# Edge stage of a graph network: the gathers of node rows paced two in flight in place of fours with a pause

## The chip, the cores and the metric

The kernel runs on one core of one Trainium2 chip. The metric is the device time of one execution in microseconds; the median of several runs counts.

## The reference

Two graph layers and two mixtures of experts follow one another on 8192 nodes of 128 values. The change lies in the second of the four parts, whose expert gates come from an attention over an edge list. Cut to what matters, for the normed rows `x` (8192 x 128):

```python
h = (x_flat @ W_gat).reshape(M, HEADS, NUM_EXPERTS)          # 4 heads, 4 experts
a_src = (h * att_src).sum(-1)
a_dst = (h * att_dst).sum(-1)
e = leaky_relu(a_src[src] + a_dst[dst], negative_slope=0.2)   # one per edge and head
ee = exp(e - segment_max(e, dst)[dst])
alpha = ee / (segment_sum(ee, dst)[dst] + 1e-16)
agg = segment_sum(h[src] * alpha[:, :, None], dst).reshape(M, 16) + b_gat
scores = layernorm(agg).reshape(M, HEADS, NUM_EXPERTS).mean(1)
# the two best of four experts, weighted by their softmax:
out = out + g[..., None] * (gelu(x @ W1[ei] + b1[ei]) @ W2[ei] + b2[ei])   # for each expert ei
```

For every edge a row of its source (`h` and `a_src`) has to be fetched by index: that is the gather. The sum runs over edges with the same target.

## The kernel before

Earlier stages sort the edges by target: the nodes are cut into 64 tiles of 128, and each tile has as many records (target's place in its tile, source row) as its edges, in rounds of 128 records a tile. A record that stands for no edge is a filler, with a target that matches no node and with source row 0 (L717). The table `tab` in HBM has one row of 24 numbers (96 bytes) a node.

`edge_gates` (L936) is the edge stage. It goes through the records in rounds, here 5 (the number is read from the data), and in a round through 4 groups (`RG`) of 16 tiles (`CK`), so 20 groups and 320 gathers of 128 rows each. Each group g of the four has buffers of its own: `RC[g]` for the records, `GT[g]` for the gathered rows, `OH[g]` for one-hots. The engines run loops of their own, tied by semaphores:

- SP loads the records of a group again (`load`, L1086 to L1089, 16 KB) when VectorE has read the buffer (`gt_read`).
- POOL (L1126 to L1139) waits for a free buffer and for the records (L1130, L1132) and then issues the 16 gathers `c` of a group, one indirect DMA of 128 rows each. Before `c` = 4, 8 and 12 it waits until all gathers of the group issued so far have landed (L1135, L1136; `PACE` = 4). The first four of a group aren't held, so the last four of a group and the first four of the next go out in a row. `sem_inc(passed, 1)` behind each wait is a counter that nobody waits for.
- VectorE, for each group: reads the looked-up target terms (L1225), waits for all 16 gathers (L1230), forms the scores z (L1232 to L1235), builds the next group's one-hots (L1156), waits for ScalarE's exponential, multiplies it into the gathered rows (L1242), after which the buffer is free, splits the product into three bf16 parts, and adds up what TensorE returns (L1165, L1166).
- ScalarE and TensorE: in rounds 1 to 4 each group also carries a sixteenth of the four experts' network (512 nodes): TensorE's L1344, L1352 and L1355, ScalarE's Gelu (L1297), copy and store of 256 KB an expert (L1304, L1307). Between them lie the turned one-hots (L1366, L1286), the lookup (L1374), the exponential of the scores (L1291) and the scatter by one-hots (L1384). The exponential needs a table of its own, so a table load stands ahead of it and another behind. The order is written out by hand. Round 5 has no experts.

The stages behind (`nodes` and the later parts) start when this one has ended.

Of the kernel before, what the change touches and what calls it, by code (L numbers as in the profile page):

```python
# [935 lines left out]
def edge_gates(nc, ident, rec, tab, tab_out, rows, ctl, repeat, b_gat, ln_gamma, ln_beta, G, XT, W1, b1, W2, b2, y, YB, y_in):  # L936
# [12 lines left out]
    CK = 16  # L949
    RG = T // CK  # L950
# [6 lines left out]
    NB2 = 3  # L957
    LEAD = NG // RG
    HK = CK // 2
    PACE = 4  # L960
    a_src, a_dst = rows[:, :, HE:HE + NH], rows[:, :, HE + NH:TW]
    assert HID == K * P and K == 2 and NE == 4 and RG == 4 and LEAD == 4
    with Phase(nc, "gat") as ph:
# [9 lines left out]
        RC = [ph.sbuf(f"RC{k}", [P, CK, 2], I32) for k in range(RG)]  # L973
        rc_in = [ph.sem(f"rc_in{k}") for k in range(RG)]
        with Phase(nc, "pre") as pp:
# [7 lines left out]
            with nc.Block() as block:  # L983
                @block.sync
                def _(sp):
                    sp.dma_start(RC[0][:], rv[:, 0:CK, :]).then_inc(rc_in[0], 16)
# [37 lines left out]
        with Phase(nc, "edges") as pr:  # L1024
# [38 lines left out]
            dve_step, node_ok, node_exp, passed, counted, last_in, id_ok = pr.sems(  # L1063
                "dve_step", "node_ok", "node_exp", "passed", "counted", "last_in", "id_ok")
            w_in, b2_clear, b2_in, b2_ok, h_ok, hid_ok, y_ok, y_used = pr.sems(
                "w_in", "b2_clear", "b2_in", "b2_ok", "h_ok", "hid_ok", "y_ok", "y_used")
            y_out = [pr.sem(f"y_out{e}") for e in range(NE)]
            gt_in = [pr.sem(f"gt_in{k}") for k in range(RG)]
            START, IN_CHUNK, AHEAD, AT_END = 11, 20, 13, 12
            far = 1 << 21  # L1070

            def rounds_of(eng):
                return eng.value_load(ctl[0:1, 1:2], min_val=LEAD + 1, max_val=MOST)

            def levels_of(eng):
                return eng.value_load(levels[0:1, 0:1], min_val=1, max_val=MOST_LEVELS)
# [6 lines left out]
            with nc.Block() as block:  # L1083
# [35 lines left out]
                @block.gpsimd  # L1119
                def _(pool):  # L1120
                    nc.gpsimd.iota(node_no[:], pattern=[[1, P]], base=0, channel_multiplier=0,  # L1121
                                   allow_small_or_imprecise_dtypes=True).then_inc(counted, 1)
                    pool.wait_ge(tab_out, 16)
                    rounds = rounds_of(pool)
                    n = levels_of(pool)
                    with pool.Fori(0, n) as l:  # L1126
                        off = begin(pool, l)
                        with pool.Fori(0, rounds) as r:
                            for g in range(RG):
                                pool.wait_ge(gt_read, (off + r) * RG + g + 1)  # L1130
                                pool.sem_inc(passed, 1)
                                pool.wait_ge(rc_in[g], (off + r) * 16 + 16)  # L1132
                                pool.sem_inc(passed, 1)
                                for c in range(CK):
                                    if c and c % PACE == 0:  # L1135
                                        pool.wait_ge(gt_in[g], (off + r) * (16 * CK) + 16 * c)  # L1136
                                        pool.sem_inc(passed, 1)
                                    pool.indirect_dma_start(GT[g][:, c, :], None, tab,  # L1138
                                                            bass.IndirectOffsetOnAxis(ap=RC[g][:, c, 1:2], axis=0)).then_inc(gt_in[g], 16)  # L1139

                @block.vector
                def _(dve):
# [51 lines left out]
                    with dve.Fori(0, n) as l:  # L1194
                        off = begin(dve, l)
# [22 lines left out]
                        with dve.Fori(0, rounds) as r:  # L1218
                            step = LoopSteps(dve, dve_step, START + AHEAD + (off + r) * (RG * IN_CHUNK) + l * (AHEAD + AT_END))
                            now = step.now  # L1220
                            for g in range(RG):
                                k = (off + r) * RG + g
# [4 lines left out]
                                now(nc.vector.tensor_tensor(lim[:], adv[:], among(ext[:, 0:NH], CK), ALU.add))  # L1227
                                now(nc.vector.scalar_tensor_tensor(out=most[:], in0=lim[:], scalar=0.2, in1=lim[:], op0=ALU.mult, op1=ALU.max))
                                now(nc.vector.tensor_scalar(most[:], most[:], shift[:], None, ALU.subtract))
                                dve.wait_ge(gt_in[g], (off + r) * (16 * CK) + 16 * CK)  # L1230
                                dve.sem_inc(passed, 1)
                                now(nc.vector.tensor_tensor(lg[:], GT[g][:, :, HE:HE + NH], adv[:], ALU.add))  # L1232
                                now(nc.vector.scalar_tensor_tensor(out=z[:], in0=lg[:], scalar=0.2, in1=lg[:], op0=ALU.mult, op1=ALU.max))
                                now(nc.vector.tensor_tensor(z[:], z[:], most[:], ALU.subtract))
# [231 lines left out]
class LoopSteps:  # L1466
# [10 lines left out]
    def now(self, ins):  # L1477

        self.eng.wait_ge(self.sem, self(ins))
# [1414 lines left out]
```

## Time and profile before

| what | us |
|---|---|
| median of 3 runs (3789.74 to 3795.51) | 3791.26 |
| the profiled execution | 3795.8 |
| its span, first to last instruction | 3794.2 |
| the edge stage in it, about 1862 to 2462 | 600 |
| POOL's gathers in it (L1138), busy | 326.8 |
| 320 gathers, median of one on POOL | 0.952 |

All times in rows are microseconds from the span's start unless marked ns. POOL's 0.95 us is the time in which it writes what the DMA engines are to do; the rows move afterwards, and the semaphore tells of their landing. "Idle before" is the time that the engine stood still ahead of an instruction, with what ended it. SPq and ACTq are the DMA issues of SyncE and ScalarE, which aren't busy time.

### The profile page before, as it was taken

How to read it: one execution, taken by the hardware profiler on the slowest of the kernel's cores; microseconds unless marked ns; L12 is line 12 of the kernel's file. 1: busy time of each engine (PE TensorE's matmuls, PEld its weight loads, DVE VectorE, ACT ScalarE, POOL GpSimd, SP SyncE). 2: the span in 40 equal slices, each digit the busy share in tenths (PEclk: the TensorE clock that was granted, in tenths of full speed). 3: DMA queues.
4: the chain of work that ended last, by engine and by line, in shares of the span. 5: the costliest groups of instructions: out<-in, count | busy, mean ns of one | idle time of the engine just before them, and what ended most of it. 6: DMA issues, size and time to landing. Idle time of an engine off the chain costs nothing. (4 is left out here: it accounts for less than half of the span.)

```text
span 3794.2 us, 55281 instructions
## 1 busy us (share of the span) xinstructions
PE 2749.4 (72%) x16302; PEld 1672.1 (44%) x16302; DVE 2363.5 (62%) x4497; ACT 1369.4 (36%) x2278; POOL 1079.5 (28%) x1034
## 2 busy tenths in 40 slices
PE   0432126879999999995577775025999999949994
PEld 0432125734444444442445444024555555626662
DVE  9999898678788887878533233387434444443333
ACT  5310100067787787875344443024011000002221
POOL 0000100177777400000255555400011111214442
PEclk9999999989999999997588888555999999979997
DMA  5999891056454544542111111162333333324446
GB/s 199 357 380 410 308 411 67 9 184 211 164 202 160 193 180 181 203 161 85 26 42 46 43 41 40 6 216 84 102 106 104 106 106 108 108 68 128 127 125 190
DMA packets 233149, 567.75 MB, mean 150 GB/s; under 512 B 52065, under 2 KB 93384, under 8 KB 224446
## 3 DMA queue, kind: packets, MB, share of 16 engines
q1 hardware_dynamic: 145318, 375.39, 28.8%
q10 hardware_dynamic: 56152, 163.80, 11.5%
q0 software_dynamic: 31552, 27.13, 3.2%
q8 instruction: 46, 0.75, 0.1%
q14 instruction: 81, 0.66, 0.1%
HBM read 442.65 MB, written 125.39 MB: 150 GB/s over the span
## 5 line engine op out<-in xcount | busy, mean ns | idle before, releaser
L1781 PE MATMUL at_out<-at_pt,top_H 128*128 128x512 f32 x2048 | 931.0, 601 | 34.7 <-ACT at_agg L1633 30.0
L1623 ACT ACTIVATE at_rl<-at_qrow,at_less,at_steep 128x512 f32<-128x512 f32 x1024 | 742.2, 803 | 87.6 <-DVE at_pt L1709 41.7
L1709 DVE SCALAR_TENSOR_TENSOR at_pt<-at_rl,at_turned 128x1024 f32<-128x1024 f32 x512 | 626.1, 1223 | 155.4 <-PE at_out L1781 80.3
L1998 PE MATMUL at_out<-at_parts,at_a 128*128 128x387 bf16 x4096 | 687.7, 328 | 22.7 <-DVE at_parts L2071 15.7
L1781 PEld LDWEIGHTS at_out<-at_pt,top_H 128*128 128x128 f32 x2048 | 372.7, 190 | 438.5 <-issue 397.9
L1998 PEld LDWEIGHTS at_out<-at_parts,at_a 128*128 128x128 fp8e4 x4096 | 399.5, 98 | 297.9 <-issue 28.0
L896 POOL DMA_INDIRECT rec<-at_part x304 | 389.8, 1282 | 105.0 <-issue 89.7
L1138 POOL DMA_INDIRECT edges_GT<-tab,gat_RC x320 | 326.8, 1021 | 259.9 <-DMA edges_GT<-tab,gat_RC 163.0
L1946 POOL DMA_INDIRECT slots<-at_Y,at_dest x128 | 123.4, 964 | 643.5 <-DVEq L2176 607.5
L645 PE MATMUL pack_bp<-top_weights,sort_recs 128*128 128x8 bf16 x1696 | 75.8, 170 | 234.2 <-DMA sort_recs<-in_adj_dram 234.2
L2449 PE MATMUL ex_hp<-ex_XS,ex_WB 128*128 128x512 f32 (+1 forms) x472 | 217.5, 597 | 1.5 <-DMA ex_WB<-wts 1.5
L2555 POOL DMA_INDIRECT y<-ex_YS,ex_to x156 | 153.5, 984 | 199.5 <-DVE ex_YS L2536 162.0
L1344 PE MATMUL edges_hp<-top_H,edges_up 128*128 x256 | 163.8, 774 | 52.1 <-issue 33.7
L2033 ACT ACTIVATE at_small<-at_small 128x4 f32<-128x4 f32 x16 | 3.3, 205 | 536.8 <-DVEq L2129 536.8
L2515 DVE TENSOR_TENSOR ex_HH<-ex_SU,ex_hp 128x512 f32<-128x512 f32 (+1 forms) x118 | 80.9, 686 | 162.3 <-ACT ex_SU L2493 135.2
L645 PEld LDWEIGHTS pack_bp<-top_weights,sort_recs 128*128 128x128 fp8e4 x1696 | 61.7, 106 | 249.5 <-DMA sort_recs<-in_adj_dram 141.7
L1121 POOL IOTA edges_node_no<- 128x128 f32 x1 | 0.2, 239 | 573.9 <-POOLq L60 573.9
L2493 ACT ACTIVATE ex_SU<-ex_hp 128x512 f32<-128x512 f32 (+1 forms) x118 | 70.3, 596 | 235.0 <-PE ex_hp L2449 186.9
L1355 PEld LDWEIGHTS edges_yp<-edges_down,f_YB 128*128 128x128 f32 x1024 | 141.7, 213 | 23.3 <-issue 20.2
L1700 DVE TENSOR_SCALAR at_turned<-at_packed 128x512 uint16<-128x512 uint16 x520 | 147.7, 285 | 0.0
L863 PE MATMUL bucket_histc<-bucket_OFC,bucket_OPC 128*128 128x64 bf16 x896 | 119.9, 303 | 28.3 <-DVE bucket_OPC L914 28.3
L1355 PE MATMUL edges_yp<-edges_down,f_YB 128*128 128x128 f32 x1024 | 139.0, 294 | 0.0
(543 smaller groups left out, 3577.8 us busy)
## 6 DMA issues: line engine op xcount, KB each, us to landing
sort_recs<-in_adj_dram SPq DMA_DIRECT2D x212, 512.0 KB, 8.9
at_adj<-in_adj_dram SPq DMA_DIRECT2D x192, 512.0 KB
adjT<-at_turned ACTq DMA_DIRECT2D x64, 1024.0 KB
at_a<-adjT SPq DMA_DIRECT2D x128, 512.0 KB
bucket_raw<-in_adj_dram ACTq DMA_DIRECT2D x120, 512.0 KB, 10.2
ex_WB<-wts SPq DMA_DIRECT2D x42, 533.0 KB
y<-f_YB ACTq DMA_DIRECT2D x64, 256.0 KB
f_YB<-y SPq DMA_DIRECT2D x16, 1024.0 KB, 11.0
```

The costliest lines, as they stand in the source:

```text
L645: ins = nc.tensor.matmul(BP[:, u % 2, o:o + WORDS // 4], raw_bits[s % NR][:, k * P:(k + 1) * P, 0], weights[:], start=True, stop=True)
L896: pool.indirect_dma_start(rec, bass.IndirectOffsetOnAxis(ap=part[h][:, c, 2:3], axis=0), part[h][:, c, 0:2], None, bounds_check=LAST, oob_ ...
L1138: pool.indirect_dma_start(GT[g][:, c, :], None, tab, bass.IndirectOffsetOnAxis(ap=RC[g][:, c, 1:2], axis=0)).then_inc(gt_in[g], 16)
L1344: nc.tensor.matmul(HP[:, k, :], up[:, e, k * P:(k + 1) * P], XT[:, bass.ds(slab[0] * GQ, GQ), :], start=True, stop=True).then_inc(h_ok, 1)
L1355: ins = nc.tensor.matmul(YP[:, q * D:(q + 1) * D], HH[e % 2][k][:, q * P:(q + 1) * P], down[:, e, k, :], start=False, stop=(q == GQ - 1 an ...
L1623: ins = nc.scalar.activation(RL[v % NBUF][:, k, :], qrow[:], ACT.Relu, bias=less[:], scale=steep[:, u:u + 1])
L1700: ins = nc.vector.tensor_scalar(planes[m % 2][:, :, :, b, :], PK[:, m * JP:(m + 1) * JP, :].rearrange("p j (t w) -> p j t w", t=RT), b, 0x ...
L1709: nc.vector.scalar_tensor_tensor(out=PT[v % NBUF][:], in0=RL[v % NBUF][:], scalar=1.0, in1=AT[v // VP % 2][:, 2 * (v % VP):2 * (v % VP) + ...
L1781: ins = nc.tensor.matmul(OUT[:], H[:, u, :], PT[v % NBUF][:, k, :], start=(u == 0), stop=(u == T - 1))
L1998: ins = nc.tensor.matmul(OUT[:, g, x, 0:3 * D1], ones[c % NBUF][:, j, x * P:(x + 1) * P], parts[:, u].rearrange("p k d -> p (k d)"), start ...
L2449: ins = nc.tensor.matmul(HP[0:n, k, s, :], WB[b][:, w:w + n], XS[b][:], start=True, stop=True)
L2555: pool.indirect_dma_start(y, bass.IndirectOffsetOnAxis(ap=to[b][:, q:q + 1], axis=0), YS[b][:, q, :], None, bounds_check=2 * N - 1, oob_is ...
```

## The change

Each buffer gets two semaphores in place of one, and gather c counts up the one of c % 2. From the third gather of a group on, POOL waits before each gather for the landing of the one two places ahead of it; the pauses ahead of c = 4, 8 and 12 go. VectorE waits for both semaphores of a buffer. Nothing else is touched.

```diff
-    PACE = 4
+    FLIGHT = 2
...
-            gt_in = [pr.sem(f"gt_in{k}") for k in range(RG)]
+            gt_in = [[pr.sem(f"gt_in{k}_{f}") for f in range(FLIGHT)] for k in range(RG)]
...
                                 for c in range(CK):
-                                    if c and c % PACE == 0:
-                                        pool.wait_ge(gt_in[g], (off + r) * (16 * CK) + 16 * c)
+                                    if c >= FLIGHT:
+                                        pool.wait_ge(gt_in[g][c % FLIGHT], (off + r) * (16 * CK // FLIGHT) + 16 * (c // FLIGHT))
                                         pool.sem_inc(passed, 1)
                                     pool.indirect_dma_start(GT[g][:, c, :], None, tab,
-                                                            bass.IndirectOffsetOnAxis(ap=RC[g][:, c, 1:2], axis=0)).then_inc(gt_in[g], 16)
+                                                            bass.IndirectOffsetOnAxis(ap=RC[g][:, c, 1:2], axis=0)).then_inc(gt_in[g][c % FLIGHT], 16)
...
-                                dve.wait_ge(gt_in[g], (off + r) * (16 * CK) + 16 * CK)
-                                dve.sem_inc(passed, 1)
+                                for f in range(FLIGHT):
+                                    dve.wait_ge(gt_in[g][f], (off + r) * (16 * CK // FLIGHT) + 16 * CK // FLIGHT)
+                                    dve.sem_inc(passed, 1)
```

## Rows read from the trace of the kernel before

**Rows 1.** Windows of the stage: busy us by engine (count), clock, DMA share, GB/s

```profile
core 0: us, PE busy (x) PEld busy (x) DVE busy (x) ACT busy (x) POOL busy (x), PEclk, DMA share, GB/s
1893.00:2326.00 433.00, 310.37 (x1939) 211.34 (x1940) 134.63 (x296) 184.28 (x255) 243.24 (x240) 0.84 0.17 43
```

**Rows 2.** Waits of the stage: who for whom, us in total, times, longest

```profile
POOL edges_GT L1138 <- DMA edges_GT<-tab,gat_RC: 163.0, 54, 5.5
...
DVE edges_lg L1232 <- DMA edges_GT<-tab,gat_RC: 85.9, 13, 15.4
...
ACT edges_val L1291 <- DVEq L1236: 54.6, 3, 18.5
...
ACT L1291 <- ACT f_YB L1304: 10.7, 15, 0.7
...
ACT L1291 <- issue: 5.5, 1, 5.5
```

**Rows 3.** Timeline of ScalarE (start, us, what, idle before): groups 2 and 16

```profile
1926.36 1.28 ACT L1291 ACT_TABLE_LOAD   x1 [0.73 <-ACT f_YB L1304]
...
2334.19 1.28 ACT L1291 ACT_TABLE_LOAD   x1 [0.70 <-ACT f_YB L1304]
```

**Rows 4.** Timeline of POOL: first gathers of groups 2 and 17

```profile
1892.91 0.95 POOL L1138 DMA_INDIRECT edges_GT<-tab,gat_RC  x1 [0.30 <-issue]
...
2326.06 0.95 POOL L1138 DMA_INDIRECT edges_GT<-tab,gat_RC  x1 [0.30 <-issue]
```

**Rows 5.** Timeline of POOL and SP's queue: a record load in group 5

```profile
1989.57 0.33 SPq L1089 DMA_DIRECT2D gat_RC<-rec  x1
1989.65 0.95 POOL L1138 DMA_INDIRECT edges_GT<-tab,gat_RC  x1 [0.30 <-issue]
...
1996.08 0.95 POOL L1138 DMA_INDIRECT edges_GT<-tab,gat_RC  x1 [5.48 <-DMA edges_GT<-tab,gat_RC]
```

**Rows 6.** Timeline of POOL: group 2 into 3, then pauses before thirteenth gathers

```profile
1918.54 0.95 POOL L1138 DMA_INDIRECT edges_GT<-tab,gat_RC  x1 [0.30 <-issue]
1919.79 0.95 POOL L1138 DMA_INDIRECT edges_GT<-tab,gat_RC  x1 [0.30 <-issue]
...
1923.57 2.09 POOL L1138 DMA_INDIRECT edges_GT<-tab,gat_RC  x1 [0.30 <-issue]
1927.79 0.95 POOL L1138 DMA_INDIRECT edges_GT<-tab,gat_RC  x1 [2.13 <-DMA edges_GT<-tab,gat_RC]
...
2032.39 0.95 POOL L1138 DMA_INDIRECT edges_GT<-tab,gat_RC  x1 [2.08 <-DMA edges_GT<-tab,gat_RC]
...
2205.20 0.95 POOL L1138 DMA_INDIRECT edges_GT<-tab,gat_RC  x1 [2.18 <-DMA edges_GT<-tab,gat_RC]
...
2234.03 0.95 POOL L1138 DMA_INDIRECT edges_GT<-tab,gat_RC  x1 [2.43 <-DMA edges_GT<-tab,gat_RC]
```

**Rows 7.** Timeline of VectorE in group 2: scores and the next one-hots

```profile
1921.05 0.26 DVE L1232 TENSOR_TENSOR edges_lg<-edges_GT,edges_adv 128x64 f32<-128x64 f32 x1 [4.48 <-DMA edges_GT<-tab,gat_RC]
...
1921.86 0.19 DVE L1235 TENSOR_SCALAR edges_z<-edges_z 128x64 f32<-128x64 f32 x1
...
1922.55 2.29 DVE L1156 TENSOR_TENSOR edges_OH<-edges_node_no,edges_df 128x2048 bf16<-128x2048 f32 x1
```

**Rows 8.** Timeline of POOL and VectorE in round 5

```profile
2415.83 0.95 POOL L1138 DMA_INDIRECT edges_GT<-tab,gat_RC  x1 [0.30 <-issue]
...
2419.08 0.22 DVE L1232 TENSOR_TENSOR edges_lg<-edges_GT,edges_adv 128x64 f32<-128x64 f32 x1 [14.96 <-DMA edges_GT<-tab,gat_RC]
...
2420.59 2.29 DVE L1156 TENSOR_TENSOR edges_OH<-edges_node_no,edges_df 128x2048 bf16<-128x2048 f32 x1
...
2430.43 0.95 POOL L1138 DMA_INDIRECT edges_GT<-tab,gat_RC  x1 [0.30 <-issue]
2434.34 0.95 POOL L1138 DMA_INDIRECT edges_GT<-tab,gat_RC  x1 [2.96 <-DMA edges_GT<-tab,gat_RC]
...
2445.79 0.95 POOL L1138 DMA_INDIRECT edges_GT<-tab,gat_RC  x1 [0.30 <-issue]
2449.44 0.23 DVE L1232 TENSOR_TENSOR edges_lg<-edges_GT,edges_adv 128x64 f32<-128x64 f32 x1 [15.39 <-DMA edges_GT<-tab,gat_RC]
```

**Rows 9.** Timeline of POOL: two pauses before ninth gathers, groups 9 and 17

```profile
2111.77 0.95 POOL L1138 DMA_INDIRECT edges_GT<-tab,gat_RC  x1 [3.69 <-DMA edges_GT<-tab,gat_RC]
...
2342.96 0.95 POOL L1138 DMA_INDIRECT edges_GT<-tab,gat_RC  x1 [4.46 <-DMA edges_GT<-tab,gat_RC]
```

## The prediction

> **What bounds the kernel now.** The diff touches the edge stage alone, so I read that: windows first, then the waits, then timelines of one engine at a time. By the windows no engine is full there: POOL is busy 243 of 433 us in rounds 1 to 4 [rows 1]. So some chain of waits sets it, and the list of waits names the candidates. POOL waits 163 us in 54 pieces for its own gathers, VectorE 86 us for gathers, but ScalarE waits for VectorE's scores only 3 times, all of them in round 5; before that the table load ahead of its exponential never stands still for longer than 0.7 us but in the first group [rows 2].
>
> Hence two streams run side by side. The experts' chain (TensorE and ScalarE) takes (2334.19 - 1926.36) / 14 = 29.13 us a group [rows 3]. POOL takes (2326.06 - 1892.91) / 15 = 28.88 us a group [rows 4]. The two are equal because a load of records ties POOL to the experts: it is issued when VectorE has read a buffer, which is after the exponential, and a gather issued 0.08 us after it is followed only 6.43 us later [rows 5]. An undisturbed gather at the end of a four is followed 0.95 + 2.18 = 3.13 us after its start [rows 6]. This repeats: in 14 of those 15 groups the pause ahead of the ninth gather is longer than the group's other two. Scores are ready 4.3 us before ScalarE turns to them (1922.05 against 1926.36) [rows 3, 7], so rounds 1 to 4 forgive a late gather a little. Round 5 has no experts: VectorE waits 15 us a group for gathers [rows 8], and POOL's last gather ends the stage. What counts is when POOL has issued all 320.
>
> **The change, part by part.** POOL's body of a group goes from 3 waits to 14. Gathers c = 0 and 1 of a group still go at once, 1.26 us apart; each later one goes when the one two places ahead has landed. Behind each new wait on POOL lie only later gathers; who waits for those is VectorE at L1230, then ScalarE at L1289, and SP's next record load. No DMA is added or moved.
>
> *The pauses.* Before: four gathers take 3 x 1.26 + 3.13 = 6.91, three times, and the last four 5.04, in all 25.77 us. After: a pair takes 3.13, since its second gather starts 1.26 after the first and is ready before the pair's turn ends; seven pairs and 2.52 for the pair that the next group follows without a wait: 24.43 us. That is a gain of 1.34 us a group. The pauses ahead of thirteenth gathers show 2.08 to 2.43 of idle time, 2.18 in the middle [rows 6], so a pair is 3.03 to 3.38.
>
> The Trainium skill prices this otherwise: its page DMA: Bandwidth & Descriptors, section Anatomy of one DMA — SWDGE (gpsimd) path, puts a gpsimd DMA at about 2.0 us plus its bytes over 436e3 a microsecond. For 12 KB that is an estimate of 2.03 us, under the 2.52 us that POOL needs for two gathers, and no wait would bite; the trace differs, with 3.13 us from the start of a gather to the start of the one that waited for it [rows 6]. The sum goes by the trace; what the other would give is rival B.
>
> *The one-hots' hold.* VectorE's is_equal over 2048 elements takes 2.29 us; a gather that starts in it ends 0.82 us after its end (2.09 in place of 0.95) [rows 6, 7]. It starts 4.01 us after the last gather of a group. Today it catches a gather issued in a run of eight and costs 1.14 us in 9 of 15 groups. With two in flight the third gather of a group starts 1.26 + 3.13 = 4.39 after that last one, inside it: it ends at 4.01 + 2.29 + 0.82 = 7.12 in place of 5.34. Cost 1.78 us. Ends: 1.14 as today, 1.9.
>
> *The record load's hold.* Today the pause at the ninth gather shows 5.48 - 2.18 = 3.3 us of it where the gather was issued with the load, 1.5 where the four began earlier [rows 5, 9]. Pauses are 163 us [rows 2] of the 581 from the first gather to the last, so much of a hold can pass unseen; with two in flight some gather's landing is always awaited, so the whole hold counts, wherever it falls. Ends 1.5 and 3.3; I take 3.0, near the row in which one gather alone was held.
>
> *The experts' stores.* Four 256 KB stores a group pass; in today's pauses they show as 2.43 against 2.18 [rows 6]. Three of the four fall outside the record load's hold: 0.3 us a group, ends 0 and 0.75.
>
> *Extra sequencer work.* 11 more waits and increments on POOL a group, one on VectorE. At each group's start POOL already passes two met waits and two increments, and the gather starts 0.30 us after the one before, as any other [rows 4]: nothing. VectorE's second wait falls after a landing that it awaits anyway: under 0.1 us.
>
> *Rounds 1 to 4.* 24.43 + 1.78 + 3.0 + 0.3 = 29.5 against 28.88: POOL loses 0.63 us a group, 9.5 us over 15. Low end 24.43 + 1.14 + 1.5 = 27.1 (a gain of 27 us), high end 24.43 + 1.9 + 3.3 + 0.75 = 30.4 (23 us lost). The experts hide none of it, because POOL goes into round 5 from where it stands.
>
> *Round 5.* Its records are mostly fillers that point at row 0 (L717), and a gather ahead of a pause is followed 3.91 us after its start [rows 8]; some pauses are 0.15 shorter, so 3.85. A group is 7 x 3.85 + 2.52 = 29.47; three of those and 28.21 to the last start make 116.6. The one-hots' hold is 1.8 (2420.59 is 4.76 after 2415.83; the third gather would start at 5.11, and ends at 7.87 in place of 6.06), four times: 7.2. Two record loads fall in it, which show 4.46 - 2.96 = 1.5 today [rows 8, 9]; at 2.3 each, 4.6. Sum 128.4 against 2445.79 - 2326.06 = 119.7 [rows 4, 8]: 8.7 us lost, ends 2 and 12.
>
> Together 18.2 us lost. The stages behind the edge stage start later and stay as long. The profiled execution took 3795.8 us (span 3794.2), 4.5 over the median 3791.26 and at the top of the three runs; I add to the median: 3809.5, in round numbers 3810 us.
>
> **Rivals.**
> A, faster: the finer pacing wins. If the record load holds two gathers no longer than 1.5 us and the one-hots stay at 1.14, POOL gains 1.8 us a group, gets ahead of the experts, which four buffers allow, and enters round 5 27 us earlier; less 2 there, 3766. It decides at holds that add up to 4.4 us a group: below that POOL is faster than today. For it: 1.34 us a group are truly saved, and one pause shows only 1.5. Against: every landing is now awaited, so holds have nowhere to hide.
> B, much faster, or no pacing at all: the landing two places back is already there when POOL arrives. Then a group takes 16 x 1.26 = 20.2 us, POOL runs up to three groups ahead, round 5 finds its rows landed, and its groups take 2449.44 - 2419.08 - 15.39 = 15.0 us instead of 30.4 [rows 8]: 3 x 15.4 = 46 less, 3745. Against: every undisturbed pause shows 3.03 us or more from start to start [rows 6]. The Trainium skill's 2.0 us (DMA: Bandwidth & Descriptors, the section named above) would lead here; no row of this trace agrees with it.
> C, no change: the one-hots' hold and the record load's overlap (one gather held by both), rounds 1 to 4 stay at 28.9, round 5 loses 6: 3797.
> D, slower still: POOL's loss eats the 4.3 us ahead of ScalarE's exponential by the seventh group, the experts then wait for gathers, the record loads move with them and hit more: 2 us a group and 14 in round 5, 3835.
>
> **How the numbers follow.** Forecast (8 to 31 us lost) 0.66, D 0.06, C 0.15, A 0.09, B 0.04. About 0.2%, 7.6 us, is what a measurement of this kernel tells from no change. Slower is the forecast and D, 0.72; the same C, 0.15; faster A and B, 0.13. The forecast alone spans 3799 to 3822; from 3788 to 3828 it takes in most of C and the near edges of A and D, some 0.8.
>
> **What would show it.** Right: gathers on POOL in pairs, 1.26 and about 1.9 us apart, pauses of about 0.9 us after each pair; one gather of over 2 us near the third of most groups; one pause of 3 to 4 us a group close behind a record load; group starts 29.5 us apart in rounds 1 to 4 and 31 to 34 in round 5; VectorE's wait for gathers up. Wrong: POOL ahead of VectorE in round 4 (A, B), idle times of 0.30 between all gathers (B), group starts 29 us apart and the stage's end where it was (C), or ScalarE's exponential waiting for VectorE in most groups (D).

## The result, and the profile after

The changed kernel takes 3828.57 us (median of 6 runs, 3823.65 to 3833.36), the kernel before 3790.50 on the same chip (6 runs): a ratio of 1.0099, 95% interval [1.0086, 1.0112], or 38 us more. Slower was forecast, but 18 us of it. The profiled execution took 3834.07 us, its span 3832.4.

The window of the same fifteen groups as in [rows 1], in the changed kernel:

```profile
1899.30:2347.83 448.53, 316.93 (x1980) 214.41 (x1980) 135.17 (x300) 185.97 (x258) 256.09 (x240) 0.82 0.17 42
```

The fifteen groups take 448.5 us instead of 433.2. POOL's 240 gathers are busy for 256.1 us in place of 243.2, since more of them are stretched. The waits of the stage, against [rows 2]:

```profile
DVE edges_lg L1233 <- DMA edges_GT<-tab,gat_RC: 217.8, 20, 20.6
...
POOL edges_GT L1138 <- DMA edges_GT<-tab,gat_RC: 150.4, 89, 4.7
...
ACT edges_val L1292 <- DVEq L1237: 82.0, 4, 23.7
ACT L1292 <- issue: 61.8, 12, 8.4
...
ACT L1292 <- DVEq L1237: 21.1, 4, 6.1
```

VectorE now waits for gathers in all 20 groups (13 before), and ScalarE's exponential stands still ahead of its table load in all sixteen groups of rounds 1 to 4: 83 us in 16 pieces, where the kernel before had 0.7 us a group. So the experts' chain now stands still in each group until POOL's rows have landed. POOL's timeline, the end of group 4 and the first gathers of group 5, answers to [rows 4 to 6]:

```profile
1987.54 0.95 POOL L1138 DMA_INDIRECT edges_GT<-tab,gat_RC  x1 [0.95 <-issue]
1988.80 0.95 POOL L1138 DMA_INDIRECT edges_GT<-tab,gat_RC  x1 [0.30 <-issue]
1990.05 0.95 POOL L1138 DMA_INDIRECT edges_GT<-tab,gat_RC  x1 [0.30 <-issue]
1991.31 0.95 POOL L1138 DMA_INDIRECT edges_GT<-tab,gat_RC  x1 [0.30 <-issue]
1993.22 2.72 POOL L1138 DMA_INDIRECT edges_GT<-tab,gat_RC  x1 [0.95 <-issue]
1996.24 0.95 POOL L1138 DMA_INDIRECT edges_GT<-tab,gat_RC  x1 [0.30 <-issue]
1998.05 1.01 POOL L1138 DMA_INDIRECT edges_GT<-tab,gat_RC  x1 [0.86 <-issue]
2002.20 0.95 POOL L1138 DMA_INDIRECT edges_GT<-tab,gat_RC  x1 [3.14 <-DMA edges_GT<-tab,gat_RC]
```

Beside it, in the same kernel, VectorE's one-hots, SyncE's record load and ScalarE's table load:

```profile
1991.97 0.31 DVE L1236 TENSOR_SCALAR edges_z<-edges_z 128x64 f32<-128x64 f32 x1
...
1992.82 2.29 DVE L1156 TENSOR_TENSOR edges_OH<-edges_node_no,edges_df 128x2048 bf16<-128x2048 f32 x1
```

```profile
1996.10 0.33 SPq L1089 DMA_DIRECT2D gat_RC<-rec  x1
```

```profile
1992.45 1.28 ACT L1292 ACT_TABLE_LOAD   x1 [5.91 <-issue]
```

Group 5 begins at 1990.05. Its third gather starts 0.40 us after the one-hots and takes 2.72 us, to 0.83 us behind their end. The load of 1996.10 then holds the sixth gather, which starts 4.15 us after the fifth. Both holds are in each of groups 2 to 16, the second as a step of 4.05 to 4.70 us. ScalarE's table load, which names no releaser, starts 0.17 us after the last operation on the scores (1992.28): it had waited for them.

To see where 38 us went, I cut both spans at the first gather, the group starts and the attention stage (from the last gate on VectorE to the last row sent). A second pair of profiles was taken later in one series (series 4 below).

| stretch, us more than before | forecast | first pair | second pair |
|---|---|---|---|
| ahead of the first gather | 0 | 1.9 | -1.2 |
| first group | 0 | 4.5 (28.15 to 32.61) | 3.6 |
| groups 2 to 16 | 9.5 | 15.4 (28.88 to 29.90 each) | 35.7 (27.17 to 29.54) |
| round 5, first gather to last scores | 8.7 | 9.1 (123.4 to 132.5) | 9.5 |
| attention loop | 0 | 6.4 (771.6 to 778.0) | 1.5 |
| rest | 0 | 0.9 | 0.2 |
| span | 18.2 | 38.2 | 49.3 |

### The profile page after: what moved, and what is told of

Read it like the earlier page. It is cut to its first block and busy times, and to the rows that moved or that the text cites. A ratio compares the mean times of both kernels' runs of the same rounds, so it can differ in the third digit from the quotient of the medians.

```text
span 3832.4 us, 55541 instructions
## 1 busy us (share of the span) xinstructions
PE 2753.9 (72%) x16302; PEld 1671.1 (44%) x16302; DVE 2361.7 (62%) x4497; ACT 1367.9 (36%) x2278; POOL 1085.9 (28%) x1034
## 5 line engine op out<-in xcount | busy, mean ns | idle before, releaser
L1138 POOL DMA_INDIRECT edges_GT<-tab,gat_RC x320 | 340.1, 1063 | 276.0 <-DMA edges_GT<-tab,gat_RC 150.4
L1345 PE MATMUL edges_hp<-top_H,edges_up 128*128 x256 | 173.4, 815 | 113.2 <-ACT f_YB L1298 96.3
```

The lines of the kernel that those rows point to most:

```text
L1138: pool.indirect_dma_start(GT[g][:, c, :], None, tab, bass.IndirectOffsetOnAxis(ap=RC[g][:, c, 1:2], axis=0)).then_inc(gt_in[g][c % FLIGHT] ...
L1345: nc.tensor.matmul(HP[:, k, :], up[:, e, k * P:(k + 1) * P], XT[:, bass.ds(slab[0] * GQ, GQ), :], start=True, stop=True).then_inc(h_ok, 1)
```

## The experiments

Five series; the kernels of one share a chip and the runs of the kernel before. Its median moved from series to series (3795.9, 3776.2, 3772.5, 3768.8, 3795.0), which in the end turned out to be part of the answer (series 1 and 2 are on the same chip), so every ratio is to before in the same series. "Group" is the mean period of POOL's groups 2 to 16.

| series, kernel | median us | ratio to before [95%] | group | stage |
|---|---|---|---|---|
| 1 after_noload | 3767.9 | 0.9926 [0.9909, 0.9943] | 26.87 | 542.0 |
| 1 before_noload | 3761.3 | 0.9906 [0.9889, 0.9922] | 26.98 | 543.3 |
| 1 fours_twosem | 3803.5 | 1.0022 [1.0007, 1.0037] | 29.05 | 586.9 |
| 1 flight4 | 3943.1 | 1.0404 [1.0343, 1.0465] | 34.93 | 717.7 |
| 2 eights | 3795.7 | 1.0046 [1.0015, 1.0078] | 28.50 | 597.6 |
| 2 fours_all | 3842.7 | 1.0178 [1.0150, 1.0207] | 31.30 | 633.4 |
| 2 before_pairs | 3774.4 | 0.9997 [0.9982, 1.0013] | 28.08 | 572.4 |
| 2 after_pairs | 3797.2 | 1.0058 [1.0041, 1.0075] | 28.50 | 590.1 |
| 3 before_timed | 3768.3 | 0.9986 [0.9971, 1.0001] | 27.18 | 556.2 |
| 3 before_poolload | 3784.8 | 1.0036 [1.0023, 1.0049] | 28.45 | 580.2 |
| 3 before_sems | 3774.5 | 1.0004 [0.9988, 1.0020] | 27.79 | 569.0 |
| 3 after_first | 3825.9 | 1.0140 [1.0115, 1.0165] | 30.32 | 619.1 |
| 4 after_again | 3814.7 | 1.0116 [1.0096, 1.0137] | 29.54 | 607.2 |
| 4 after_timed | 3807.6 | 1.0092 [1.0072, 1.0113] | 29.02 | 600.9 |
| 4 before_late | 3768.9 | 0.9994 [0.9982, 1.0007] | 27.45 | 563.3 |
| 4 before_again | 3763.3 (one) | | 27.17 | 558.3 |
| 5 before_shift | 3797.1 | 1.0008 [0.9992, 1.0024] | 28.61 | 577.7 |
| 5 shift_timed | 3770.0 | 0.9929 [0.9905, 0.9952] | 27.19 | 555.0 |

(The stage runs from the first gather to the last scores; 584.7 and 613.6 in the first profiles of before and after.)

**Is it the record load? after_noload and before_noload.** Both load each buffer's records once, and count the semaphore up where a reload was. The reloads are left out, so every round works on the first round's records, and round 5 has no fillers.

```diff
+                    for g in range(1, RG):
+                        sp.dma_start(RC[g][:], rv[:, g * CK:(g + 1) * CK, :]).then_inc(rc_pre, 16)
...
-                        sp.dma_start(RC[g][:], rv[:, first, :]).then_inc(rc_in[g], 16)
+                        sp.sem_inc(rc_in[g], 16)
```

> The changed kernel, but the four record buffers are loaded once, ahead of the stage, and the reloads (L1089) are replaced by semaphore increments, so every round works on the first round's records (part of the computation is left out; round 5 then has no fillers). Theory HOLDS: two in flight saves 1.3 us a group in pauses, and loses more because the record load (2.5 us a group in the changed profile) and the one-hots (1.8 us) now fall on POOL in full. Without the loads a group on POOL takes 24.4 + 1.8 + 1.1 = 27.4 us or less in place of 29.9, POOL gets ahead of the experts (29.1 us a group), and the time falls by 60 to 80 us to about 3755. Rival PACE: the pairs' own rhythm costs it, loads or not; groups stay near 29.9 us in rounds 1 to 4, and the time falls only by what the fillers of round 5 cost, some 15 us, to about 3813.

> The kernel before with the same edit (records loaded once, reloads replaced by increments; part of the computation is left out). Theory HOLDS: a group on POOL takes 25.8 + 1.1 = 26.9 us in place of 28.9, POOL gets ahead of the experts, about 3743, so the two versions lie within 15 us of each other where they were 38 apart. Rival PACE: 28 us a group or more, and the distance of 30 to 40 us to the changed kernel with the same edit stays.

The same fifteen groups in after_noload and before_noload:

```profile
1900.48:2303.54 403.06, 306.08 (x1966) 210.63 (x1966) 135.12 (x300) 185.24 (x258) 255.75 (x241) 0.86 0.18 46
```

```profile
1897.69:2302.35 404.66, 300.88 (x1949) 207.40 (x1949) 133.70 (x296) 182.95 (x255) 244.16 (x240) 0.87 0.18 46
```

The two kernels come within 6.6 us of each other, and their groups within 0.11 us. (Round 5, without its fillers, is 23.6 us shorter than in the changed kernel and 13.6 shorter than in the kernel before; so the groups are compared, not the whole times.) The reloads cost the changed kernel 29.90 - 26.87 = 3.03 us a group (forecast 3.0) and the kernel before, as profiled, 28.88 - 26.98 = 1.90. The one-hots' hold stays (4.9 us from the third gather to the fifth, 1.8 over a free pair). But the experts kept up with 27 us a group. So 29.13 was not their own pace. POOL did not get ahead of them either, and both kernels stayed above their forecasts of 3755 and 3743 us.

**Is it the semaphores? fours_twosem and before_sems.** The first has two semaphores a buffer and the old pauses, the second four semaphores that nothing uses.

```diff
+            spare = [pr.sem(f"spare{k}") for k in range(RG)]
```

> Only the semaphores of the change: two a buffer, both waited for by POOL at its three pauses and by VectorE, the fours with a pause as before. Theory HOLDS: no difference to the kernel before, 3790 within 0.2%, groups of 28.9 us. Rival SEMAPHORES (the extra waits and increments, or the split counts, cost the time): well above 3800.

> The kernel before with four semaphores more, which nothing uses. If the number of semaphores costs time behind the edge stage: 5 to 8 us over before in the same call, with the loop of the attention stage, from the gates to its last row, at 777 to 778 us in place of 771.6. If it doesn't, and the 6 us there are those of the changed instructions or the spread of single runs: within 3 us of before.

In the stage two semaphores cost next to nothing: 29.05 us a group against 28.88. Part of fours_twosem's 8 us lies behind it: its attention loop took 777.7 us. So did the others with split semaphores of the first pair and of series 1 (777.5 to 778.1 in the changed kernel, after_noload and flight4), against 771.6 and 772.6 in the kernel before and before_noload. Four against two is hardly the spread of single executions; the longer loop goes with the change. Four unused semaphores cost nothing (before_sems, loop 768.8), but in that series the changed kernel's loop was hardly longer either (after_first, 769.9), so this run doesn't settle whether the number is the cause. What makes 5 to 6 us there and 1.5 in series 4 stays open.

**Would more in flight be better? flight4, eights, fours_all.** Rival B had promised 3745 us if no wait bit. Four in flight:

```diff
-    FLIGHT = 2
+    FLIGHT = 4
```

> The change with four in flight on four semaphores a buffer: each gather from the fifth on waits for the one four places ahead. Theory HOLDS: four gathers take POOL 5.0 us, an undisturbed landing is seen after 3.1, so no wait bites but in a hold, and 1.9 us of each record load's hold is covered: 20.2 + 1.5 + 1 = 23 us a group, POOL runs up to the buffers' limit ahead of the experts, round 5 finds most rows landed: about 3745. Rival SEMAPHORES: 12 waits a group are nearly as many as the change's 14, so near 3825. Rival QUEUE (more in flight lands later, so that nothing is gained): near 3790.

POOL does what B says, 16 gathers 1.26 us apart, and the kernel loses 147 us. In flight4's timelines one such run of POOL, and VectorE, TensorE and ScalarE in it:

```profile
2274.08 1.09 POOL L1138 DMA_INDIRECT edges_GT<-tab,gat_RC  x1 [15.89 <-DMA gat_RC<-rec]
...
2293.05 0.95 POOL L1138 DMA_INDIRECT edges_GT<-tab,gat_RC  x1 [0.30 <-issue]
2309.75 0.95 POOL L1138 DMA_INDIRECT edges_GT<-tab,gat_RC  x1 [15.76 <-DMA gat_RC<-rec]
```

```profile
2275.08 0.32 DVE L1166 TENSOR_TENSOR edges_acc<-edges_acc,edges_red 128x160 f32<-128x160 f32 x1
2297.20 0.36 DVE L1225 TENSOR_REDUCE edges_adv<-edges_lk 128x64 f32<-128x192 f32 x1 [21.80 <-DMA sort_recs<-in_adj_dram]
```

```profile
2285.46 0.36 PE L1375 MATMUL edges_lk<-gat_near,edges_OHT 128*128 128x12 bf16 x8 [3.97 <-issue]
```

```profile
2297.21 1.26 ACT L1298 ACTIVATE f_YB<-edges_hp,edges_b1col 128x512 f32<-128x512 f32 x2 [11.89 <-DMA at_adj<-in_adj_dram]
```

The lookup that VectorE waits for ends at 2285.8 by the profile; VectorE goes on at 2297.20 and ScalarE at 2297.21, 3.2 us after POOL's run has ended. The releasers named are transfers of a long finished stage: the profile finds none. I took from this the theory BURST: an unbroken run of gathers holds up the other engines' hand-offs until it ends. It was tried from both sides, with a pause every eighth gather (runs of sixteen) and with a further pause ahead of groups 1 to 3 of a round (no run of eight).

```diff
-    PACE = 4
+    PACE = 8
```

> The kernel before with the pause ahead of every eighth gather in place of every fourth: POOL issues sixteen gathers in an unbroken run (eight at a group's end, eight at the next one's start). OWN PACE, the theory of the prediction: the experts' chain takes 29.13 us a group whatever POOL does, and POOL needs two pauses less, some 3.7 us a group: it gets ahead, no slower than before, 3750 to 3795 us. BURST: while POOL issues gathers without a pause, VectorE, ScalarE and TensorE don't get on from waits that are long met; a run twice as long holds them twice as long, groups take 31 to 36 us and the kernel 3830 to 3920 us, with VectorE's sum of the lookup (adv) standing idle behind a finished lookup for up to 15 us in most groups.

```diff
+                                if g:
+                                    pool.wait_ge(gt_in[g - 1], (off + r) * (16 * CK) + 16 * CK)
+                                    pool.sem_inc(passed, 1)
                                 for c in range(CK):
```

> The kernel before with one pause more, ahead of the first gather of groups 1, 2 and 3 of a round, which waits until all gathers of the group before have landed: runs of four in three groups of four, and the run of eight is left only where a round begins. Both theories expect it slower, as POOL pays one pause more, 1.87 us, in three groups of four, and the one-hots' hold in most: groups of 30 us, 3800 to 3825 us. They differ in where the other engines stand. OWN PACE: the experts keep 29.13 us a group and ScalarE's exponential goes straight behind the last copy of an expert, as before. BURST: VectorE's long idle times ahead of its sum of the lookup (59 us in 6 pieces before) stay only where a round begins, under 25 us, and ScalarE's table load waits for scores in the other groups, 2 us and more.

In eights POOL goes through the first five groups' gathers with one pause a group, until no buffer is free. VectorE and POOL there:

```profile
1919.24 0.32 DVE L1166 TENSOR_TENSOR edges_acc<-edges_acc,edges_red 128x160 f32<-128x160 f32 x1
1970.31 0.36 DVE L1225 TENSOR_REDUCE edges_adv<-edges_lk 128x64 f32<-128x192 f32 x1 [50.74 <-DMA sort_recs<-in_adj_dram]
```

```profile
1969.70 0.95 POOL L1138 DMA_INDIRECT edges_GT<-tab,gat_RC  x1 [0.30 <-issue]
```

VectorE stands still for 50.7 us and starts as POOL's last gather is written. The whole kernel loses little by it (1.0046, both forecasts missed), since POOL has then three groups in hand and round 5 finds its rows landed. In fours_all such waits nearly vanish, as BURST says. Of ScalarE's, put down to old transfers, these are left (in the kernel before L1304's alone made 82.6 us in 17 pieces):

```profile
ACT edges_OHT L1289 <- DMA pj_Y<-in_x_dram: 5.7, 5, 1.4
...
ACT f_YB L1307 <- DMA adjT<-at_turned: 4.1, 1, 4.1
```

The waits of VectorE and ScalarE in the stage that are put down to transfers of earlier stages, summed from the waits of each profile: 655 us in flight4 and 328 in eights (runs of sixteen), 83 to 263 in the kernels with runs of eight (174 and 103 in two profiles of before), 22 in fours_all, 0 to 42 with two in flight (none in the first profile of after).

fours_all's time is 1.0178 times before's, more than either theory said: the run of four meets the whole one-hots' hold and the load's (groups of 32.5 us, and 29 where the run of eight is left). So the longer the runs, the longer the other engines stand; and short ones leave POOL exposed.

The traces' semaphore events say where the delay lies. All 53 of flight4's waits (655 us) and all 42 of eights' (328 us) are for a semaphore that TensorE counts up, and its count is recorded at most 0.3 us before the waiting engine goes on: for the lookup above at 2297.06, while the end at 2285.8 is a modelled one, as all ends of matmuls in a profile are. So these waits were not yet met, and it is TensorE's signals that come late. ScalarE's are not held up in the same run: its copy ends at 2285.32, and the lookup that waited for it starts at 2285.46. Nor is it the fetching of code: flight4's instruction queues have no packet between 2092.4 and 2557.0 us. Why TensorE's signals come late isn't shown.

**Fewer loads, or loads of POOL's own: before_pairs, after_pairs, before_poolload, after_first.** Two groups' records in one transfer:

```diff
-                        sp.dma_start(RC[g][:], rv[:, first, :]).then_inc(rc_in[g], 16)
+                        sp.dma_start(RP[g // 2][:], rv[:, first, :]).then_inc(rc_two[g // 2], 16)
```

> The kernel before with the records of two groups loaded at once, 32 KB in one transfer for two of 16 KB, when both buffers have been read; the same bytes, half as many loads. HOLDS, by which it is the number of loads that costs: half of what the kernel without reloads gained (35 us) is won, 3772 to 3782 us, and the first groups, which today meet three loads in a row, meet one. If a load holds by its bytes: within 4 us of before, 3788 to 3796 us.

> The changed kernel with the records of two groups loaded at once, 32 KB in one transfer for two of 16 KB, when both buffers have been read. HOLDS: half of the gain of the changed kernel without reloads (about 62 us): 3795 to 3805 us, so that the change costs 20 to 25 us in place of 38; pauses of over 2.5 us behind a load in every second group only. If a load holds by its bytes: 3825 to 3835 us, every second group with a hold of twice the length.

The changed kernel gains as forecast: groups alternate between 30 us (with a load) and 27, and the loss falls to 21 us. The kernel before gains nothing, as the rival by bytes had said, but the trace gives another reason. Of the seven loads in groups 3 to 15 six fell behind the fifth gather, with groups of 29.1 to 30.0 us there and 27.0 to 27.5 in the others, and their steps into the ninth, 4.4 to 6.5 us, are hardly longer than with 16 KB; and before itself took 3776 us in this series, 20 less than in series 1. Which place its own loads had there isn't known, as it wasn't profiled.

```diff
+                                h = (g + RG - 1) % RG
+                                pool.wait_ge(gt_read, (off + r) * RG + g + RG)
+                                pool.sem_inc(passed, 1)
+                                pool.dma_start(RC[h][:], rv[:, firsts[g], :]).then_inc(rc_in[h], 16)
```

> The kernel before, in which POOL itself issues each reload of records, behind the sixteenth gather of a group and so in the middle of the run of eight; SyncE issues none in the stage, and the first three groups' records are loaded ahead. HOLDS: no pause meets a load; POOL pays one DMA issue more a group, 1.0 to 1.3 us, and saves 1.9 to 2.4: 12 to 25 us under before in the same call. If the hold moves with the load: pauses ahead of the fifth gather of 5 us, and the time is 10 to 20 us over before.

The load's hold is gone (steps of 3.1 to 3.7 us at the pauses of groups 2 to 16, but for one of 4.3), but the issue costs POOL 0.6 us a group and pushes the run deeper into the one-hots, whose hold goes from 1.1 to 1.9 us: 12 us slower, a miss. after_first loads the first four groups' records ahead.

```diff
-                                load(bass.ds(r * T + (g + 1) * CK, CK), (g + 1) % RG, (off + r) * RG + g + 1)
+                                load(bass.ds(r * T + T + g * CK, CK), g, (off + r + 1) * RG + g)
```

> The changed kernel with the records of the first four groups loaded ahead of the stage, in place of three loads in a row while the first gathers run; every later reload stays, one round ahead as before. HOLDS: the first group's period falls from 32.6 to 28 to 29.5 us and nothing else moves: 3 to 5 us under the changed kernel, 1.008 to 1.009 times before in the same call. If the first group's loss isn't due to the loads: no difference, 1.010.

Its first group takes 28.06 us in place of 32.61. In after_noload, which has no record loads there either, it takes 30.01, with SyncE's loads of parameters later against the first gather. So 2.6 to 4.5 us of the first group are the three loads. The time doesn't show the gain (1.0140, above both forecasts), as the other groups took 30.32 us; why isn't shown.

**Is it the place of the load? before_timed, after_timed, before_late, before_again, after_again.** before_sems had given the hint. Its instructions are before's, yet its groups were of two kinds: mostly 27 to 28 us with a step of 3.1 to 3.7 us into the ninth gather, and in five groups 28.5 to 29.7 with one of 4.2 to 5.4, according to when the load was issued. before_timed ties the load to the run of eight, after_timed does the same in the changed kernel, before_late ties it to the pause ahead of the fifth gather (the count goes up there, and SyncE waits for one more).

```diff
+                        sp.wait_ge(at_end, k + 2)
+                        sp.sem_inc(passed, 1)
...
                                         pool.sem_inc(passed, 1)
+                                        if c == 3 * PACE:
+                                            pool.sem_inc(at_end, 1)
```

> The kernel before, in which SyncE waits, ahead of each reload of records, also for a semaphore that POOL counts up when it passes the pause ahead of the thirteenth gather of the group under way. The reload then falls into the run of eight that follows, whose first seven landings nobody waits for. HOLDS: the load is over (some 4 us) before the next pause (10 us later); the pause ahead of the ninth gather goes from 5.2 back to 3.2 and groups from 28.9 to 27.0, as in the kernel without reloads: 28 to 35 us under before in the same call. BURST, if it holds SyncE's hand-off too: the load is issued only at the end of the run of eight, the hold moves to the pause ahead of the fifth gather, and the time is within 6 us of before.

> The changed kernel, in which SyncE waits, ahead of each reload of records, also until POOL has passed the wait ahead of the thirteenth gather of the group under way. PLACE: nothing is won, as every landing is awaited there too: within 5 us of the changed kernel, groups of 29.5 to 30.3 us, with the step of over 4 us now behind the thirteenth gather or at the start of the next group. If the place matters for two in flight as it does for fours: groups near 27.5 us and 25 to 35 us under the changed kernel.

> The kernel before, in which SyncE waits, ahead of each reload of records, also until POOL has passed the pause ahead of the fifth gather of the group after, so that the load falls between that pause and the one ahead of the ninth gather. PLACE: every group has the pause of 5 us and more ahead of its ninth gather, groups take 28.8 to 29.6 us, and the kernel is 25 to 35 us over its twin with the load in the run of eight (3768 us), 3790 to 3805 us, whatever the kernel before does in this call. If the load's place isn't the cause of the 27.1 and 29 us: within 8 us of that twin.

> The kernel before once more, for its profile in the same call as the changed kernel's. PLACE: the groups of a run fall into two kinds, 27 us with a pause of 3.1 to 3.4 us ahead of the ninth gather and 28.5 to 30 us with one of 4.3 us and more, and the run's time follows from how many there are of each. The loop of the attention stage takes as long as in the changed kernel's profile of this call if its 6 us were the spread of single runs, 6 us less if they belong to the change.

> The changed kernel once more, in one call with the kernel before and with versions whose record loads have a fixed place. PLACE, the theory now: in the kernel before a group takes 27.1 us where its record load falls into the run of eight, as nobody waits for those landings, and 29 us where it falls between the pauses ahead of the fifth and the ninth gather; in the changed kernel every landing is awaited and the load costs 2.5 us wherever it falls. So the changed kernel stays at 3822 to 3834 us while the kernel before moves, and the change costs 35 us where before is near 3792 and 50 us or more where before is near 3773. If the chip as a whole is faster in this call, both are lower and the ratio stays at 1.010.

before_again, timelines of SyncE's queue and of POOL around the load:

```profile
2113.22 0.24 SPq L1089 DMA_DIRECT2D gat_RC<-rec  x1
```

```profile
2110.74 2.15 POOL L1138 DMA_INDIRECT edges_GT<-tab,gat_RC  x1 [0.30 <-issue]
2115.02 0.95 POOL L1138 DMA_INDIRECT edges_GT<-tab,gat_RC  x1 [2.13 <-DMA edges_GT<-tab,gat_RC]
...
2118.80 0.95 POOL L1138 DMA_INDIRECT edges_GT<-tab,gat_RC  x1 [0.30 <-issue]
2122.43 0.95 POOL L1138 DMA_INDIRECT edges_GT<-tab,gat_RC  x1 [2.67 <-DMA edges_GT<-tab,gat_RC]
```

The load is issued while POOL stands in the pause ahead of the fifth gather (2115.02), when the four gathers that POOL waits for are already written. The pause is no longer for it (4.28 us into the fifth gather, as in before_timed, whose load lies elsewhere), and the step into the ninth gather is 3.63 us, the largest of this run, where [rows 5] show 6.43. Over the sixteen loads that fall in groups 2 to 17 (steps of groups 2 to 16, as fillers lengthen those of 17):

| profile | load issued | step into the ninth gather | group |
|---|---|---|---|
| before, first | 14 of 16 between 1.3 and 4.2 us after the fifth gather | 4.8 to 6.4 for these | 28.88 |
| before_again | all in the pause ahead of the fifth | 3.1 to 3.6 | 27.17 |
| before_timed | 0.5 us ahead of the thirteenth | 3.1 to 3.7 | 27.18 |
| before_late | 0.5 us ahead of the fifth | 3.1 to 4.2 | 27.45 |

So a load costs the kernel before some 2 us a group in one place and about 0.2 in another (27.17 against 26.98 without reloads). before_late missed its forecast: a load issued 0.5 us ahead of the fifth gather is not yet late. One issued 0.7 to 0.9 us behind it is, in part (steps of 4.2 to 4.4 us in before_sems). So no run has tied the load to the late place; it was seen where it came about by itself. before_timed missed too, with 4 us in place of 28 to 35, as the kernel before took 3772 in its series and so had little to gain. In the changed kernel the place hardly matters. after_timed:

```profile
2148.87 0.33 SPq L1092 DMA_DIRECT2D gat_RC<-rec  x1
```

```profile
2149.37 0.95 POOL L1143 DMA_INDIRECT edges_GT<-tab,gat_RC  x1 [1.05 <-issue]
2150.62 0.95 POOL L1143 DMA_INDIRECT edges_GT<-tab,gat_RC  x1 [0.30 <-issue]
2155.03 0.95 POOL L1143 DMA_INDIRECT edges_GT<-tab,gat_RC  x1 [3.45 <-DMA edges_GT<-tab,gat_RC]
```

The same load that before_timed hides costs here 5.66 us from the thirteenth gather to the fifteenth, 2.5 over a free pair. after_timed is 7 us under after_again, 2 over what was expected. What moves the kernel before from one place to the other isn't shown; in the late one its ScalarE turns to the scores 2.2 to 5.8 us after they are ready in groups 2 to 16, in the early one it waits for them in 14 of the first 16.

**Pauses one gather earlier: before_shift and shift_timed.** The pauses move so that one of them lies over the one-hots; shift_timed ties the load to the run of eight as well.

```diff
-                                    if c and c % PACE == 0:
+                                    if c in (3, 7, 11):
```

> The kernel before with its three pauses one gather earlier, ahead of the fourth, eighth and twelfth gather of a group in place of the fifth, ninth and thirteenth. The run of eight stays a run of eight. PLACE, said of the one-hots too: they start 4.01 us after the last gather of a group and hold a gather that starts in them; the third gather starts 3.77 us after that last one, ahead of them, and the fourth, which now waits for a landing, would start only at 6.9, when they are nearly over. So the 1.1 us that the step of 4.3 us shows over one of 3.15 goes: groups of 26.0 us where the load falls into the pause, 10 to 18 us under before in the same call. If the hold comes back in another form, or the experts set the pace at 27 us: within 5 us of before.

> The same with the three pauses one gather earlier, and with SyncE held, ahead of each reload of records, until POOL has passed the last pause of the group under way, so that the load falls into the run of eight. PLACE: both holds are hidden, groups of 25.8 to 26.2 us (POOL's own 25.77), 15 to 22 us under before in the same call, and a narrower spread of times than before's. If the experts set the pace at 27 us: within 5 us of before.

The shift alone gains nothing; in groups 5 to 16 its loads fell 1.7 to 4.5 us behind the gather that ends a pause, with steps of 4.7 to 6.3 us into the eighth. With the load tied down as well the kernel is 25 us under before and 27 under before_shift; before's 3795 us in this series look like its late place, though it wasn't profiled here. Against before at its early place (3769 us in series 4) nothing is won. Groups are now mostly either 25.8 us, POOL's own pace, or 28.4, and 27.19 in the mean, as in before_timed without the shift. So the gain is the load's place; that of the one-hots is given back in about every second group, where they are late and meet another gather.

## Why the prediction was half right

The forecast put the loss at 18 us and it was 38. Of the 20 us between, 6.4 lie in the attention loop and 4.5 in the first group, both of which the sum put at nothing, 5.9 in groups 2 to 16 (0.39 each), 1.9 ahead of the first gather, 0.4 in round 5 and 0.9 in the rest.

**Side, and each pair.** Slower was right, and for the reason given: a free pair takes 3.14 to 3.18 us (forecast 3.13), and holds that a four hides are all paid. Summed over alternate gathers of a mean group, the changed kernel's 29.90 us are 24.43 for free pairs as forecast; 1.78 for the one-hots, as forecast; 2.49 at the fifth to seventh gathers for the load, forecast 3.0; 0.70 in the other pairs, forecast 0.3 for the stores; and 0.50 at the group's end, forecast nothing. The last was a missed step: the load holds the sixth gather, the second of its pair, so the pairs behind it mostly run from the sixth with the seventh to the fourteenth with the fifteenth. The sixteenth then waits by itself, and from the fifteenth to the next group it takes 3.02 us, not 2.52. In series 4 the sum of 29.5 was met (29.54). Round 5 was sized well: 9.1 against 8.7.

**The first group.** It was left at its old time, without a reason. It loses 4.5 us; of these at least 2.6 are three record loads in a row, which meet gathers of which each landing is awaited (after_first and after_noload).

**The experts' "29.13 us a group".** This reading failed. It took the pace of a chain that followed another for its own. Two kernels without reloads ran at 27 us, experts included; and the exponential's late start, which I read as slack of 4.3 us, was in part ScalarE waiting for TensorE's late signals in runs of eight. The experts' own pace beside short runs wasn't measured: POOL was groups ahead of them only in eights and flight4, where exponentials came 29.6 and 36.4 us apart. The forecast's time did not hang on it, since the sum went by POOL, but rivals A and D did. D's sign came true, ScalarE waiting for VectorE, from the first groups on; its cause, slack eaten by the seventh group, did not.

**The stages behind.** "Stay as long" failed by 6.4 us in the first pair; the second shows 1.5. By fours_twosem, after_noload and flight4 the longer loop goes with the split semaphores, whose cost the sum had put at nothing; why its size differs stays open.

**The profile as a fixed point.** The sum was made against one execution in which the load fell in its late place in 14 of 16 groups. The holds of 3.3 and 1.5 us were read as the range of a cost; both were taken at the late place, and there is another that costs next to nothing. In the first pair before was profiled at the late place, and its six runs (3785 to 3796 us) lie together. In series 4, where before was profiled at the early one, the same change costs 46 us.

**Rival B.** The waits bite: POOL waits 89 times for landings. From a gather to the one that waited for it the changed kernel's trace has 3.06 us or more in groups 2 to 16. The Trainium skill's page DMA: Bandwidth & Descriptors, section Anatomy of one DMA — SWDGE (gpsimd) path, gives 2.0 us plus bytes for a whole DMA; from gather to gather the trace decides against it. Of the 3.13 us of [rows 6] 0.95 are POOL's writing, and the 2.18 behind it lie near the page's figure. And where no wait bites (flight4), B's 3745 us come out as 3943, for a reason that no rival had.

## What to carry to other kernels

A pause behind several transfers waits once for all of them: a hold that is over before that pause costs nothing there. Before pacing one by one, list what else uses the same queues and engines in that time, and charge each to every landing that becomes awaited. And before taking a chain's period for its own pace, look for a run in which the other chain is faster: two equal periods can mean that one follows the other.

## What was not expected of the hardware

In runs of sixteen gathers on POOL, VectorE and ScalarE stood still for 22 and 12 us (VectorE for 51 us in eights). They waited for TensorE, whose signal for the lookup is recorded 11.2 us after the end that the profile models for it. Nothing in the trace names the cause.

Two profiles of the kernel before differ by 26 us in the stage (558.3 and 584.7) with a 16 KB load falling in another place against the pauses. One more wait on SyncE keeps it 0.5 us ahead of the thirteenth gather (before_timed); in shift_timed, which has it, the whole kernel was 27 us under the same kernel without.

VectorE's comparison of two SBUF operands stretches a gather's 0.95 us on POOL to 2.72 (0.83 us past its end); in the changed kernel no gather that starts outside it takes more than 1.1 us after the first group. The Trainium skill's page SBUF — State Buffer, section Who interferes with whom, has a two-input operation contend with GpSimd's reads, and infers that it doesn't stall the writing of descriptors; for these gathers, which also read their indices from SBUF, the trace shows the stall.
